# An attention and expert layer on one core: the order of the instructions of VectorE, ScalarE, GpSimd and TensorE inside a batch is changed

### What does this kernel compute?

```python
def reference(x, Wq, bq, Wk, bk, Wv, bv, Wo, norm_w, router_w, rn_g, rn_b, w1, ln_g, ln_b, w2, on_g, on_b):
    # x: (32, 256, 128) f32; 16 heads of 8; 4 experts, hidden 256
    xn = layernorm(x)
    # attention branch on xn
    q, k, v = (split(xn @ W.T + b) for W, b in ((Wq, bq), (Wk, bk), (Wv, bv)))
    q, k = (rope(rmsnorm(t, norm_w)) for t in (q, k))
    pattern = square(einsum('bqhd,bkhd->bhqk', q, k) / 8) * causal
    attn = xn + einsum('bhqk,bkhd->bqhd', pattern, v).reshape(B, S, 128) @ Wo.T
    # expert branch on xn
    g = softmax(layer_norm(xn, rn_g, rn_b) @ router_w.T)
    w, idx = top_k(g, 2);  w = w / (sum(w) + 1e-8)
    hid = relu(layer_norm(einsum('bsd,edh->bseh', xn, w1), ln_g, ln_b))
    out = sum(take(einsum('bseh,ehd->bsed', hid, w2), idx) * w)
    return x + attn + layer_norm(out, on_g, on_b)
```

### What does the change do?

No instruction is added, removed or moved to another engine. The calls in the `batch` functions of VectorE, ScalarE, GpSimd and TensorE come in another order. On TensorE, `expert_out` of the last expert moves ahead of `attention_out`, the second and third `hidden` come earlier, and the last two `weigh_values` stand together at the end of the pass. On ScalarE the relus come earlier and `widen` comes last. On GpSimd `residual` follows `rope_sin` and `scale_values` precedes `finish`. On VectorE most of the small router and norm steps move; `input_norm`, which makes the rows that TensorE transposes at the start of the next pass, becomes the last call.

```diff
--- before.py
+++ after.py
@@ -815,88 +815,86 @@
                 h, n, m, q = j - 1, j + 1, j + 2, 1 - p
                 has_h, has_j, has_n, has_m = exists(h), exists(j), exists(n), exists(m)
                 if has_j:
+                    std_columns(j, 1)
                     router_rank(j, 1)
-                    std_columns(j, 1)
+                if has_h:
+                    scale_z(h, q)
+                if has_n:
+                    xt_low(n, q)
+                if has_j:
                     router_logits(j, 2)
                     router_rank(j, 2)
-                if has_h:
-                    scale_z(h, q)
-                if has_j:
                     router_rank(j, 3)
                 if has_n:
-                    xt_low(n, q)
-                    x_twice_low(n, q)
+                    router_var(n, q, 1)
+                if has_j:
+                    router_weights(j, p, 0)
                 if has_h:
                     combine(h, q, 2, 0)
                     combine(h, q, 2, 1)
                 if has_n:
                     rope_cos(n, 0)
-                if has_j:
-                    router_weights(j, p, 0)
-                if has_n:
                     rope_cos(n, 1)
                 if has_m:
                     input_stats(m, p)
-                if has_n:
-                    router_var(n, q, 1)
-                if has_j:
+                if has_j:
+                    router_weights(j, p, 1)
                     gate_total(j)
                 if has_m:
                     input_moments(m, p)
-                if known(j) and j == -1:
-                    setup_gram()
-                if has_n:
-                    variances(n, q, 0)
+                if has_j:
+                    router_weights(j, p, 2)
+                if has_n:
+                    x_twice_low(n, q)
                 if has_h:
                     combine(h, q, 3, 0)
                     combine(h, q, 3, 1)
-                if has_n:
+                if known(j) and j == -1:
+                    setup_gram()
+                if has_n:
+                    variances(n, q, 0)
                     rope_sum(n)
+                if has_j:
+                    router_weights(j, p, 3)
                 if has_h:
+                    add_attention(h, q)
                     output_stats(h, q)
-                    add_attention(h, q)
-                if has_j:
-                    router_weights(j, p, 1)
                 if has_n:
                     variances(n, q, 1)
                 if has_h:
                     output_moments(h, q)
+                if has_j:
+                    router_weights(j, p, 4)
+                if has_n:
+                    stack_low(n)
                 root2_input(m, q, has_n, has_m, has_h)
-                if has_n:
-                    stack_low(n)
-                if has_j:
-                    router_weights(j, p, 2)
+                if has_j:
+                    combine(j, p, 0, 0)
+                    combine(j, p, 0, 1)
                 if has_n:
                     mean_squares(n, 0)
                 newton2(m, 0)
-                if has_j:
-                    router_weights(j, p, 3)
                 newton2(m, 1)
-                if has_j:
-                    router_weights(j, p, 4)
+                if has_n:
+                    mean_squares(n, 1)
                 newton2(m, 2)
-                if has_j:
-                    combine(j, p, 0, 0)
-                    combine(j, p, 0, 1)
-                if has_n:
-                    mean_squares(n, 1)
+                if has_n:
+                    hidden_std(n)
+                    router_logits(n, 0)
+                    std_columns(n, 0)
+                if has_h:
+                    output_norm(h, q)
+                if has_m:
+                    router_var(m, p, 0)
+                if has_j:
+                    combine(j, p, 1, 0)
+                    combine(j, p, 1, 1)
+                if has_n:
+                    router_logits(n, 1)
+                    mean_squares(n, 2)
+                    router_rank(n, 0)
                 if has_m:
                     input_norm(m, p)
-                if has_n:
-                    router_logits(n, 0)
-                    hidden_std(n)
-                    mean_squares(n, 2)
-                    router_rank(n, 0)
-                    std_columns(n, 0)
-                if has_j:
-                    combine(j, p, 1, 0)
-                    combine(j, p, 1, 1)
-                if has_m:
-                    router_var(m, p, 0)
-                if has_n:
-                    router_logits(n, 1)
-                if has_h:
-                    output_norm(h, q)
                 if known(j) and j == -1:
                     setup_last()
                     setup_out()
@@ -1014,23 +1012,19 @@
                 has_h, has_j, has_n, has_m = exists(h), exists(j), exists(n), exists(m)
                 if has_n:
                     x_high(n, q)
-                if has_j:
-                    gates(j)
-                if has_n:
                     xt_high(n, q)
                 if has_j:
                     take_std(j, p)
                     take_rq(j, p)
+                    gates(j)
                     square_scores(j, 0, 0)
                     square_scores(j, 0, 1)
                 if has_n:
                     take_projections(n, 0)
                     take_projections(n, 1)
+                    squares(n)
                 if has_j:
                     square_scores(j, 1, 0)
-                if has_n:
-                    squares(n)
-                if has_j:
                     square_scores(j, 1, 1)
                 if known(j) and j == -1:
                     setup_gram()
@@ -1039,6 +1033,7 @@
                 if has_n:
                     high_half(n, q)
                 if has_j:
+                    relu(j, 1)
                     square_scores(j, 2, 0)
                     square_scores(j, 2, 1)
                 roots2(m, 0)
@@ -1046,16 +1041,15 @@
                 if has_n:
                     copy_low(n)
                 if has_j:
-                    relu(j, 1)
+                    relu(j, 2)
                     square_scores(j, 3, 0)
                     square_scores(j, 3, 1)
-                    relu(j, 2)
-                if has_n:
-                    widen(n)
                 if known(j) and j == -1:
                     setup_rows()
                 if has_j:
                     relu(j, 3)
+                if has_n:
+                    widen(n)
 
             def setup_columns():
                 act.wait_ge(loaded_consts.sem, loaded_consts.per)
@@ -1136,20 +1130,18 @@
                     mask(j, 0, 1)
                 if has_n:
                     rope_sin(n)
+                    residual(n, q)
                 if has_j:
                     mask(j, 1, 0)
                     mask(j, 1, 1)
-                if has_n:
-                    residual(n, q)
-                if has_j:
                     mask(j, 2, 0)
                     mask(j, 2, 1)
                     mask(j, 3, 0)
                     mask(j, 3, 1)
+                if has_n:
+                    scale_values(n, q)
                 if has_h:
                     finish(h, q)
-                if has_n:
-                    scale_values(n, q)
 
             def setup_first():
                 g_.memset(ones_row[:], 1.0).then_inc(ones_done.sem, 1)
@@ -1367,6 +1359,7 @@
                     project(n, q, 0)
                     project(n, q, 1)
                 if has_h:
+                    expert_out(h, q, 3)
                     attention_out(h)
                 if has_j:
                     scores(j, p, 1)
@@ -1374,23 +1367,21 @@
                     setup_gram()
                 if has_n:
                     gram(n, q, 0)
-                if has_h:
-                    expert_out(h, q, 3)
                 if has_j:
                     hidden(j, p, 0)
+                    weigh_values(j, p, 0)
                 if has_n:
                     gram(n, q, 1)
                 if has_j:
-                    weigh_values(j, p, 0)
+                    hidden(j, p, 1)
                     scores(j, p, 2)
-                    hidden(j, p, 1)
+                    expert_out(j, p, 0)
+                    hidden(j, p, 2)
                     weigh_values(j, p, 1)
-                    expert_out(j, p, 0)
                     scores(j, p, 3)
-                    weigh_values(j, p, 2)
-                    hidden(j, p, 2)
                     expert_out(j, p, 1)
                     hidden(j, p, 3)
+                    weigh_values(j, p, 2)
                     weigh_values(j, p, 3)
 
             batches(pe, batch, {-2: setup_first, -1: setup_weights, 0: setup_stage_b}, 1)
```

More of the change, by code:

```diff
@@ L845, in batch @@
                     input_moments(m, p)
+                if has_j:
[3 more added lines that the diff above has]
+                if has_h:
+                    combine(h, q, 3, 0)
```

(57 more changed lines are left out.)

### What does the profiler show before the change?

How to read it: one execution, slowest core, us unless ns; L and a number is a source line. 1 busy time by engine, 2 the same in 40 slices (tenths; PEclk the granted TensorE clock), 3 DMA queues, 4 the chain that set the end, 5 groups by cost and what they waited for, 6 DMA issues and landing times.

```text
span 562.5 us, 19267 instructions
## 1 busy us (share of the span) xinstructions
PE 512.5 (91%) x5582; PEld 388.6 (69%) x5582; DVE 490.9 (87%) x2336; ACT 437.5 (78%) x973; POOL 298.4 (53%) x426
## 2 busy tenths in 40 slices
PE   5618999999999999999999999999999999999994
PEld 2605777777777777777777777777777777677773
DVE  5576899999999999999999999999999999999863
ACT  0237888888898888888888888888988888889861
POOL 1124555555665555555655555556565555556541
PEclk9999999999999999999999999999999999999998
DMA  3152554455434443444334434444344434443320
GB/s 92 32 132 86 121 129 107 85 132 124 128 107 121 122 107 99 113 122 131 112 112 122 131 79 108 127 125 126 102 128 122 112 75 131 121 131 102 106 49 19
DMA packets 122641, 60.92 MB, mean 108 GB/s; under 512 B 70764, under 2 KB 122614, under 8 KB 122616
## 3 DMA queue, kind: packets, MB, share of 16 engines
q1 hardware_dynamic: 122616, 60.63, 40.5%
HBM read 5.82 MB, written 4.19 MB: 18 GB/s over the span
## 4 chain that ended last, share of the span: by engine, by line
DVE 37%; PE 23%; issue 23%; ACT 6%; POOL 6%; DMA 1%; DVEq 1%; POOLq 0%; ACTq 0%; SPq 0%
DVE scrap L660 7%; PE ps_o L1340 4%; DVE xn L586 4%; DVE gate_den L750 3%; ACT hid_t L1010 3%; POOL rope L1101 3%; POOL probs L1093 3%; DVE r L632 2%; PE ps_h L1249 2%; PE ps_a L1278 2%; ACT probs L1003 2%; DVE stats L797 2%; DVE scale_e L756 2%; PE ps_o L1349 2%; PE ps_a L1270 2%
## 5 line engine op out<-in xcount | busy, mean ns | idle before, releaser
L1093 POOL TENSOR_SCALAR_AFFINE_SELECT probs<-probs 128x512 f32<-128x512 f32 x256 | 181.8, 715 | 104.1 <-ACT probs L1003 97.6
L1003 ACT ACTIVATE probs<-ps_s 128x768 f32<-128x768 f32 x256 | 194.6, 798 | 2.5 <-PE ps_s L1295 2.5
L1340 PE MATMUL ps_o<-w_sb,hid_t 128*128 128x128 f32 x1024 | 141.8, 281 | 0.0
L1340 PEld LDWEIGHTS ps_o<-w_sb,hid_t 128*128 128x128 f32 x1024 | 126.9, 191 | 14.2 <-issue 11.4
L1311 PE MATMUL ps_z<-probs,vz 128*32 128x256 f32 (+1 forms) x2048 | 109.8, 332 | 0.0
L1311 PEld LDWEIGHTS ps_z<-probs,vz 128*32 128x32 f32 x2048 | 53.4, 109 | 47.1 <-POOL probs L1093 14.4
L1234 PE MATMUL ps_h<-xe_h,w_h 128*128 128x256 f32 x256 | 85.1, 332 | 0.0
L778 DVE SCALAR_TENSOR_TENSOR acc<-ps_o,scale_e,acc 128x128 f32<-128x128 f32 x192 | 58.1, 343 | 24.9 <-PE ps_o L1340 23.3
L1010 ACT ACTIVATE hid_t<-ps_h 128x512 f32<-128x512 f32 x128 | 75.1, 587 | 4.4 <-PE ps_h L1236 2.7
L1236 PE MATMUL ps_h<-xe_h,w_l 128*128 128x256 f32 x256 | 72.2, 282 | 0.0
L1235 PE MATMUL ps_h<-xe_l,w_h 128*128 128x256 f32 x256 | 71.6, 280 | 0.0
(11 more groups left out here) (161 smaller groups left out, 1027.8 us busy)
## 6 DMA issues: line engine op xcount, KB each, us to landing
xe_h<-xt_h SPq DMA_DIRECT2D x32, 512.0 KB, 3.4
xe_l<-xt_l SPq DMA_DIRECT2D x32, 512.0 KB, 4.1
x_in<-in_L_attn_x SPq DMA_DIRECT2D x32, 128.0 KB, 2.2
out<-y SPq DMA_DIRECT2D x32, 128.0 KB, 1.9
qk_t<-stack SPq DMA_TRANSPOSE x64, 3.2
w_raw<-in_L_ffn_w SPq DMA_DIRECT2D x1, 512.0 KB, 4.0
w_sb<-in_L_ffn_w SPq DMA_DIRECT2D x1, 512.0 KB, 3.8
xe_h<-std_t SPq DMA_DIRECT2D x32, 4.0 KB
```

What stands on the lines that cost most here:

```text
L1003: a.activation(probs[g % 2][:, heads, :], ps_s[:, heads, 0:3 * 128], ACT.Square, scale=1.0 / DH).then_inc(s_probs.sem, 1)
L1093: g_.affine_select(out=diagonal, in_=diagonal, compare_op=ALU.is_ge, fill=0.0, base=0, pattern=[[0, 2], [0, 2], [1, 128]], channel_multipl ...
L1340: last = t_.matmul(ps_o[:, t * D:(t + 1) * D], hid_t[e % 2][:, at:at + 128], w2_sb[:, e * CH + c, :], start=(c == 0), stop=(c == CH - 1))
```

### How fast was the old version?

| what | value |
|---|---|
| measured time, median of 3 runs | 564.02 us (563.6 to 564.79) |
| the profiled execution, its own time | 564.2 us |
| span of the profiled execution | 562.5 us |
| granted TensorE clock, mean | 0.996 |
| busy over the span | PE 91%, PEld 69%, DVE 87%, ACT 78%, POOL 53% |
| busy in one pass, 299.20 to 315.20 us | PE 15.47, PEld 11.86, DVE 14.82, ACT 13.65, POOL 9.13 us |

### Faster or slower?

Change in run time: +5.1%.

| what | before | changed |
|---|---|---|
| measured time, median | 564.13 us | 592.57 us |
| ratio to before | | 1.0506, 95% interval 1.0488 to 1.0524 |
| span of the profiled execution | 562.5 us | 590.8 us |
| from VectorE's 2nd `z_t` to its 30th | 76.87 to 523.05 us | 78.05 to 550.14 us |
| one pass (that stretch over 28) | 15.94 us | 16.86 us |

The kernel became 28.4 us slower. It is lost evenly: 0.93 us in each of the 28 passes between those two marks makes 25.9 of the 28.3 us by which the spans differ. The run-in (what lies ahead of the first `z_t`) hardly matters, though TensorE's granted clock was low in it: 0.50 from 20 to 40 us, which is 1.2 GHz, after 20 us in which TensorE was busy 10.21 us. The kernel before was granted 1.00 in both stretches and was busy 12.28 us in the first. The first `z_t` starts at 60.25 us and started at 59.82 us before.

What follows compares the result with a forecast made beforehand. TensorE and VectorE were taken to bind a pass together. TensorE's 0.42 us from the relu, allowed by VectorE's 0.5 us, gave about 0.40 us over 31 passes, 12.4 us: 564.0 to 551.6 us, range 540 to 567.

Steps and rivals of the forecast that it cites:

- VectorE's term: VectorE's gate_den and two xn, stretched 1.04 us a pass, regain about half, 0.5 us, allowing TensorE's gain.
- TensorE's wait for the last relu: Before TensorE's transposes, 0.42 us a pass until the last relu has read ps_h; two weigh_values calls should cover it entirely.
- the mask waits: TensorE's weight loads wait 0.50 us a pass for GpSimd's masks; should shrink, nothing sure counted; 0.3 us more if gone.
- The way to the slower side: input_norm, VectorE's last call, ends 0.3 us after TensorE's list each pass, so transposes wait: about 573 us; slower had 0.25.

### Why was the prediction wrong?

Forecast were 551.6 us, from 540 to 567 us, a gain of 0.40 us in each pass (one pass works through one batch); it took 592.6 us, 28.4 us more than before, or 0.93 us more in each pass.

**The main cause.** More than half of the loss is one meeting of VectorE and GpSimd. The new order puts two VectorE calls, the one that makes `gate_den` and `x_twice_low`, which makes `x_low`, where GpSimd computes `rope_sin` (1.28 us), and one of the two is held until `rope_sin` ends, in every pass: `gate_den` then took 1286 ns instead of 160, or `x_low` 1516 instead of 409. With only these two calls moved away the changed kernel took 577.3 us, 15.3 us less; with `rope_sin` cut short and no call moved, 573.3 us, 19.2 us less; and with `gate_den` and the small `chosen_sum` that it needs moved under `rope_sin` in the kernel before, that one took 584.3 us, 20.1 us more. The kernel before had the variance products there, which have one input in PSUM and kept to 0.29 us beside `rope_sin`.

**Why such instructions wait.** A small held instruction ends within 0.03 us of the GpSimd instruction; `x_low`, with its 256 columns, ended 0.28 us after it. Held were instructions with two tensors in SBUF (`gate_den`, `x_low`, `rt`, `scale_e`, `std_cols`) and also `xn` and `root_in`, which read one tensor in SBUF. Which of the two neighbours is held depends on a few nanoseconds between `gate_den` and `rope_sin`: in all 14 passes in which `gate_den` started at least 7 ns after `rope_sin` it was held, and in all 16 in which it started from 13 ns before to 5 ns after `rope_sin` it was free, and `x_low`, starting 0.07 to 0.08 us after `rope_sin`, was held instead. The Trainium skill (SBUF — State Buffer, section "SBUF: two separate sides") says that VectorE and GpSimd share a port pair as an exclusive lock, held for a whole instruction, and that it concerns VectorE's instructions in a 2-port mode, or with two SBUF inputs when the GpSimd instruction reads SBUF. The trace agrees: `gate_den`, two columns and two SBUF inputs, started with `rope_sin`, which reads SBUF, at 302.39 us and took 1.29 us. Whether `xn` and `root_in` run in such a mode is not shown by these traces.

**The step that failed: the size and sign of VectorE's term.** The sum was TensorE's wait for the last relu, 0.42 us a pass, which VectorE's list was to allow by becoming 0.5 us shorter; it became 1.16 us longer. The prediction saw that `gate_den` and `xn` were stretched by GpSimd in the kernel before, 1.04 us a pass, and took half of it, 0.5 us, as won. It looked only at the instructions already stretched and not at those that the new order moves under a GpSimd instruction. In the trace `xn`, `chosen` and `ms_eps` do give back 0.98 us a pass (two `xn` at 0.23, 0.30 and 0.22). But `x_low` with `gate_den` grew by 0.57 us, `root_in` by 0.43, `rt` by 0.43, the two `scale_e` by 0.40 and `std_cols` by 0.23 us, 2.06 us in all. VectorE's busy time rose from 14.70 to 15.86 us a pass, its idle time fell by 0.24 us, and the pass grew by 0.93 us. The prediction even wrote that `gate_den` moves near `rope_sin`, and priced that only by halving the gain: held to the end of `rope_sin`, it is over 1.1 us.

**The relu wait went, and others came.** TensorE's 0.42 us wait for the last relu before the transposes is gone, as forecast. It waits there 0.36 us for `xn` instead, and 0.48 us for the last masks before the last `weigh_values`. The prediction also said that the mask waits should shrink, though it counted nothing for it; the weight loads' wait for masks grew from 0.50 to 0.75 us a pass. A wait that goes is won only if the next condition is met by then.

**The way to the slower side was the wrong one.** It was named as `input_norm` at the end of VectorE's list, at 573 us. With `input_norm` put back early the changed kernel took 600.8 us, 8.2 us more: `xn` was short and TensorE no longer waited for it, but `ffn_n` went from 364 to 528 ns and the reciprocal came so late that TensorE waited 0.67 us a pass for `r_wide`. So undoing its last place alone wins nothing. In the changed kernel VectorE waits 0.60 us a time for `xt_h`, the high half of the transposed rows that ScalarE makes, where it waited 0.23; that wait isn't due to the last place of `input_norm` alone, for with it put back early it was 0.72 us.

**What stays open: the other 13 us.** With the two calls moved, a pass took 16.38 us against 15.94. Of these 0.44 us, VectorE's busy time makes 0.16 and its idle time 0.28, and the wait for `xt_h` alone is longer by 0.35 us. That is where the time lies in the trace, not a proof. Cutting `rope_sin` and the masks short left the new order at 556.3 us and the old one at 541.5 us, so some 14.8 us stay with these GpSimd instructions short, and 13.6 of the 28.4 us go. That is a difference of two effects: the cuts free the old order too, and they end TensorE's waits for masks in the new one, so the 13.6 us are not the price of the meeting with `rope_sin`. The old order with `rope_sin` alone cut short was not run. With both cut short, in the new order, TensorE waited 0.43 us a pass for the turned `stack`, a wait that in the changed kernel itself was small. Mixtures of the lists gave 608.7 us (VectorE's old, the others new), 645.0 us (TensorE's old, with the two calls moved) and 626.8 us (only VectorE's new, with the two calls moved and ScalarE's `gates` at its new place), all slower than either whole order, so no single list can be charged.

### What carries over to other kernels?

- When an order changes and GpSimd works beside VectorE, go through each GpSimd instruction and ask what VectorE does in its span. In this kernel the products with one input in PSUM lost nothing beside `rope_sin`; a two-column instruction on SBUF tensors was held for 1.1 us. Price every new neighbour, and not only the old ones that go.
- The longest GpSimd instruction is the one to keep free. One meeting a pass with it cost 15 to 20 us in three ways of testing, while the masks, of 0.7 us, held up VectorE by 0.4 us at a time. Together the eight masks of a pass still count: cut short as well, they took the changed kernel from 573.3 to 556.3 us.
- Lists that are pipelined together are one design. Undoing one engine's list gave 608.7 to 645.0 us and told little; moving two calls or shortening one cost told the cause.

### What was not expected of the hardware?

- One of two neighbours takes the whole hold: `gate_den` at 160 or about 1286 ns and `x_low` at 409 or about 1516 ns changed places from pass to pass, with one held in each pass, and a few nanoseconds in the start of `gate_den` against `rope_sin` decided which. A mean of 629 or 1057 ns is the length of neither.
- Long GpSimd instructions cost even the kernel before 22.7 us: with `rope_sin` and the masks cut short it took 541.5 us instead of 564.2, and TensorE was busy for 399.42 of 400 us.
